# x's transposes two units ahead of their tile, the last values at the end of the projections

### What is the reference?

```python
xn = _layernorm(x)                                   # over 1024
q = _ln(silu(xn @ Wq))                               # per head of 64
kv = silu(xn @ Wkv)
k = _ln(kv[..., :C])                                 # per head of 64
v = kv[..., C:]
wp = silu(xn @ Wwin + bwin)
width, sharp = sigmoid(wp[..., :H]) * 8 + 0.5, sigmoid(wp[..., H:]) * 9.5 + 0.5
# 17 neighbours a token: k and v of 8 tokens on either side
attn = softmax(scores - (1 - sigmoid((width - rel) * sharp)) * 1e4)
a = silu((attn over v) @ Wout)
h = round8(gelu_pwl(round8(xn @ w1 + b1)))           # 4096 wide
return x + a + round8(h @ w2 + b2)
```

### What does the change do?

The transposes of x move from five units ahead of the tile's first unit to two, for tiles 4 to 14; its normalisation stays at seven. The list of units changes at its end: the values of tile 14 move behind the last key unit, so that three value units, tiles 14 and 15 and the halo, stand last. The statistics and the normalisation of tile 15 come two steps earlier, its transposes and those of the halo stay at steps 43 and 40.

```diff
         units = [(p, t) for p in range(3) for t in range(4)]
-        units += [(p, t) for t in range(4, 15) for p in range(3)]
-        units += [(1, 16), (0, 15), (3, 0), (1, 15), (2, 15), (2, 16)]
+        units += [(p, t) for t in range(4, 14) for p in range(3)]
+        units += [(0, 14), (1, 14), (1, 16), (0, 15), (3, 0), (1, 15), (2, 14), (2, 15), (2, 16)]
...
-        def x_at(i, lag):
-
-            return (i + lag) // 3 if (i + lag) % 3 == 0 and 4 <= (i + lag) // 3 <= 16 else None
+        def steps(lag, late):
+            at = [(late.get(k, 3 * k - lag), k) for k in range(4, 17)]
+            return {i: [k for j, k in at if j == i] for i in range(NU + 5)}
+
+        stats_at = steps(10, {16: 36})
+        dev_at = steps(7, {16: 38})
+        norm_at = steps(7, {16: 39})
+        turn_at = steps(2, {15: 40, 16: 43})
...
# SyncE
-                    if x_at(i, 7) is not None and x_at(i, 7) + 3 <= 16:
-                        x_load(x_at(i, 7) + 3)
+                    for k in norm_at[i]:
+                        if k + 3 <= 16:
+                            x_load(k + 3)
...
# VectorE
-                    if x_at(i, 10) is not None:
-                        x_stats(x_at(i, 10))
+                    for k in stats_at[i]:
+                        x_stats(k)
...
-                    if x_at(i, 7) is not None:
-                        x_norm(x_at(i, 7))
+                    for k in norm_at[i]:
+                        x_norm(k)
...
# ScalarE
-                    if x_at(i, 7) is not None:
-                        x_dev(x_at(i, 7))
-                    if x_at(i, 5) is not None:
-                        x_out(x_at(i, 5))
+                    for k in dev_at[i]:
+                        x_dev(k)
+                    for k in turn_at[i]:
+                        x_out(k)
...
# TensorE
-                    if x_at(i, 5) is not None:
-                        x_transposes(x_at(i, 5))
+                    for k in turn_at[i]:
+                        x_transposes(k)
```

More of the change, by code:

```diff
@@ L266, in build_nc @@
         for i in range(NU + 5):
-            if x_at(i, 5) is not None:
-                ev_x[x_at(i, 5)] = n_ev
+            for k in turn_at[i]:
+                ev_x[k] = n_ev
                 n_ev += 1
```

### What did one profiled run look like?

How to read it: one execution, slowest core, us unless ns; L and a number is a source line. 1 busy time by engine, 2 the same in 40 slices (tenths; PEclk the granted TensorE clock), 3 DMA queues, 4 the chain that set the end, 5 groups by cost and what they waited for, 6 DMA issues and landing times.

```text
span 932.5 us, 17545 instructions; the slowest of 8 cores (915.2 to 932.5 us)
## 1 busy us (share of the span) xinstructions
PE 785.6 (84%) x5808; PEld 382.2 (41%) x5808; DVE 653.8 (70%) x838; ACT 584.6 (63%) x819; POOL 373.4 (40%) x265
## 2 busy tenths in 40 slices
PE   0779889888933566867999799999999999999998
PEld 0334444444523555422333344434444444444443
DVE  2495588887759898334788665867887988886522
ACT  1485888888864566553777567667676776767300
POOL 1041132233278450415778643433344443444100
PEclk9989999999965555788999899999999999999999
DMA  8964334433249922795443442342523425233692
GB/s 173 190 98 110 69 91 114 95 91 67 59 87 138 176 71 71 117 172 145 142 136 137 159 121 73 98 130 78 169 70 93 149 76 167 72 120 96 186 343 102
DMA packets 80952, 113.06 MB, mean 121 GB/s; under 512 B 7744, under 2 KB 56896, under 8 KB 80608
## 3 DMA queue, kind: packets, MB, share of 16 engines
q1 hardware_dynamic: 62768, 83.48, 29.2%
q0 software_dynamic: 15072, 25.23, 18.5%
q10 hardware_dynamic: 3024, 3.24, 1.1%
HBM read 116.15 MB, written 29.39 MB: 156 GB/s over the span
## 4 chain that ended last, share of the span: by engine, by line
PE 38%; DMA 16%; POOL 2%; issue 1%; DVE 1%; SPq 0%; ACT 0%; DVEq 0%; POOLq 0%; ACTq 0%
PE PA L928 22%; PE PB L903 16%; DMA res<-xe 8%; DMA xe<-xm 4%; POOL xe L1069 2%; DMA out<-xe 2%; DMA xe<-res 2%; DMA w2t<-w2b 0%; DVE hm L1003 0%; DVE ghi L960 0%; PE PT L913 0%; SPq L817 0%; SPq L838 0%; DVE yo L994 0%; POOL ghi L1071 0%
## 5 line engine op out<-in xcount | busy, mean ns | idle before, releaser
L1071 POOL TENSOR_TENSOR ghi<-ghi,glo 128x512 f32<-128x512 f32 x128 | 191.5, 1496 | 201.8 <-ACT ghi L1045 201.8
L903 PE MATMUL PB<-xnT,w1t 128*128 128x512 bf16 x1024 | 247.7, 386 | 6.8 <-DVE hm L1003 5.1
L1027 ACT ACTIVATE ix<-PB,b1i 128x512 bf16<-128x512 f32 x128 | 88.0, 687 | 162.6 <-PE PB L903 103.5
L903 PEld LDWEIGHTS PB<-xnT,w1t 128*128 128x128 bf16 x1024 | 101.2, 99 | 133.3 <-issue 17.6
L1003 DVE SCALAR_TENSOR_TENSOR hm<-PB,b1s,ix 128x512 int32<-128x512 f32 x128 | 96.1, 751 | 82.2 <-ACT ix L1027 73.0
L960 DVE SCALAR_TENSOR_TENSOR ghi<-hm,ghi 128x512 f32<-128x512 int32 x128 | 131.4, 1027 | 27.1 <-POOL ghi L1071 26.8
L370 POOL TENSOR_TENSOR sv<-sv,bmean 128x1024 f32<-128x1024 f32 (+1 forms) x33 | 62.6, 1914 | 186.6 <-DVE bvar L419 186.6
L928 PE MATMUL PA<-w2t,hidA 128*128 128x512 bf16 x512 | 124.3, 385 | 4.1 <-DMA w2t<-w2b 4.1
L964 DVE SCALAR_TENSOR_TENSOR yq<-glo,ghi 128x512 int32<-128x512 f32 x128 | 98.0, 766 | 0.2
L1042 ACT ACTIVATE glo<-ix,cg 128x512 f32<-128x512 bf16 x128 | 90.8, 710 | 0.3
L1045 ACT ACTIVATE ghi<-ix,cg 128x512 f32<-128x512 bf16 x128 | 90.7, 709 | 0.0
(11 more groups left out here) (109 smaller groups left out, 1122.0 us busy)
## 6 DMA issues: line engine op xcount, KB each, us to landing
w2t<-w2b SPq DMA_DIRECT2D x100, 256.0 KB, 3.0
xr<-xm SPq DMA_DIRECT2D x16, 512.0 KB, 8.5
w2b<-w POOLq DMA_DIRECT2D x16, 512.0 KB, 6.5
w1t<-w POOLq DMA_DIRECT2D x8, 1024.0 KB, 18.8
xe<-xm SPq DMA_DIRECT2D x32, 256.0 KB, 3.0
res<-xe SPq DMA_DIRECT2D x32, 256.0 KB, 2.9
w2big<-w2b SPq DMA_DIRECT2D x14, 512.0 KB, 12.0
vw<-v_s SPq DMA_DIRECT2D x32, 192.0 KB, 3.6
```

The costliest lines, as they stand in the source:

```text
L903: ins = pe.matmul(ps1(g), w1t[:, (i // 4) * 4096 + kc * 512 + (i % 4) * 128:(i // 4) * 4096 + kc * 512 + (i % 4 + 1) * 128], xnT[:, kc * T ...
L1027: a.activation(ix[g % 3][:], ps1(g), AF.Identity, bias=b1i[:, g % FC:g % FC + 1], scale=1.0).then_inc(f_ix, 1)
L1071: gp.tensor_tensor(ghi[g % 3][:], ghi[g % 3][:], glo[g % 3][:], ALU.subtract).then_inc(f_dg, 1)
```

### How long did it take before?

| what | before |
|---|---|
| median of 3 runs | 930.46 us (929.67 to 933.77) |
| the profiled execution's own time | 934.02 us |
| its span on the slowest core | 932.5 us (cores 915.2 to 932.5) |
| TensorE busy, share of the span | 785.6 us, 84% |
| VectorE busy | 653.8 us, 70% |
| ScalarE busy | 584.6 us, 63% |
| busy in 100 to 180 us: TensorE / VectorE / ScalarE, of 80 us | 71.27 / 66.99 / 68.06 us |
| granted TensorE clock in 100 to 260 us | 1.00 |

### What was expected?

A loop through nearly full TensorE, VectorE and ScalarE was taken to set the tile period. Gains of 6 us (periods), 4 (start) and 2 (end) make 12 of 930.5 us, less 1 to 2 later: 920 us, between 912 and 929.

### Did it help?

Run time stayed within half a per cent, down by 0.44%.

The changed kernel takes 928.73 us (median of 20 runs, the lowest 922.73 us) against 932.09 us for the kernel before, run beside it (median of 20 runs, the lowest 929.67 us). The ratio is 0.9956, with a 95% interval of 0.9942 to 0.9971: about 4 us faster. In some runs the cores of one die show a lower granted clock and the run takes longer; the ratios leave these runs out and the medians do not, so a ratio need not be the quotient of two medians.

What follows compares the result with a forecast made beforehand.

Steps and rivals of the forecast that it cites:

- The period of a tile: Projection pipeline up to about 271 us: VectorE loses its 0.47 us wait and a little more, about 0.6 us a tile, 6 us.
- The start: First tiles: one 6.6 us wait for xn and VectorE's 4.3 us wait following from it; about 4 us should come back.
- The end: Before the last tile's transposes: a 3.62 us value unit moves into TensorE's 3.37 us gap; half to all counts, about 2 us.
- The change adds no work.: Projection pipeline: the change only puts transposes five units behind their normalisation, cutting the loop through the three engines, without added work.
- The gain passes through, less 1 to 2 us: Later stages wait only on this stage's end, so its 12 us pass through, less 1 to 2 us for DMA meeting other traffic.
- The way to slower: Query units have 0.5 us slack for xnT; ScalarE 1.2 us behind stalls TensorE 0.7 us a tile, about 937 us; slower: 0.06.

### Why was the prediction right in direction and three times too large?

The forecast was 920 us, 12 us won in this stage less 1 to 2 us later on. The time, 928.73 us, lies just inside the range of 912 to 929, but the gain is about 4 us, and a change within 0.5% had been given a chance of 0.15.

The main cause of the small gain is a collision that the change itself makes. With the transposes two units ahead, tile 14's fall on step 40, where the halo's stood already. Two transposes in a row then go through the two buffers of PT. The halo's waited 3.57 us for a buffer that ScalarE had still to empty, and the key unit behind them took 6.21 us near half clock instead of 3.62 us (4.88 to 6.28 us over the cores); VectorE in turn waited 5.12 us for that unit's activations. Between the query units of tiles 13 and 14 the kernel lost 8.4 us of the 10.6 us that it had won by then. When the halo's transposes alone were moved one step on, the kernel took 916.7 us, a ratio of 0.9871 to the kernel before, against 928.73 us and 0.9956 for the change as made. The projection stage then ended 11.3 us earlier than before the change, where 12 us were forecast; as made it ended 5.1 us earlier.

Point by point:

- **The period of a tile: 0.6 us over ten tiles.** Right. The period fell from 13.17 to 12.59 us: VectorE no longer waits 0.47 us for the key unit's activations, and its wait for ScalarE's root fell from 0.65 to 0.47 us. That is the wait that was to go and a little of those on ScalarE, as forecast; that VectorE's order of work then holds the stage fits these rows, but no run tests it. With the transposes put back to five units ahead and all else as changed, the wait for xn was back (22.6 us in all) and the kernel took 931.55 us, a ratio of 1.0003.
- **The start: 4 us.** Right: 3.6 us at the query unit of tile 4, and with the periods 10.6 us at that of tile 13, against 10 us forecast for the two terms.
- **The end: 2 us more.** This is the step that failed. The prediction took the end of the stage as a gap to be filled and the ten tiles as ten equal periods. It put at nothing, without a reason, what the halo's transposes, which keep their step 40, cost beside tile 14's, which move from step 37 to 40, and what tile 15's earlier statistics cost. What was weighed was right in itself: with the old order of units and the halo one step on, the stage ended 2.5 us later than with the new order. What was left out weighed 8.4 us the other way, in three units that took 13.0 us before and 21.4 us after. With the halo's transposes moved alone they took 16.2 us, so 5.2 us are the collision's. With tile 15's statistics and normalisation put back alone they took 19.6 us, so 1.8 us are theirs; the wait ahead of tile 14's transposes fell from 2.74 to 1.06 us, and the kernel's ratio stayed at 0.9953. Both were not put right together, so the last 1.4 us stay open.
- **"The change adds no work."** True of instructions, and not of time: 16 matmuls near half clock took 6.21 us instead of 3.62 us.
- **The gain passes through, less 1 to 2 us.** Not decided. From the first scores to the end the cores took 651.7 us in the mean before and 654.0 us after, each in one profiled execution. In the four other kernels that were measured, which differ from the change in the projection stage alone, the same stretch took 649.1 to 650.9 us, 3 to 5 us less than in the change. Why is not known, and so the 2.3 us between before and after say little.
- **The way to slower**, a query unit that waits for xnT because its transposes come only two units ahead, did not come: in the trace of the changed kernel the query units follow the transposes and units before them without a wait for xnT from 60 us on.

TensorE's clock in the changed kernel was 1.00 from 100 to 205.8 us, then TensorE was busy for 1.90 of 8.20 us, and the next 6 us had a mean of 0.55, between the levels of 2.4 and 1.2 GHz and near the lower. The Trainium skill says of this on the page "TensorE: Matmul & The Clock Gate", under "What's actually happening", that "the default state is throttled, and activity releases the throttle"; the trace agrees, as the unit after the slow one took 3.62 us again at a clock of 1.00.

### What carries over to other kernels?

When a recurring step is shifted, write out for every step, and above all for the last ones, which other uses of the same buffers fall on it: with two buffers, two uses in a row make the second wait for a copy that another engine has queued behind other work. A single exception in a schedule, here the 16-row halo, can take back what nine regular periods won. Read the gain at several points along the stage: it was 10.6 us at one unit and 2.2 us three units later, which names the place at once.

### What was not expected of the hardware?

A stall on TensorE can be followed by a slow unit, so that it costs more than its own length. After 6.3 us of waits in two pieces (2.74 and 3.57 us) with one set of eight transposes between them, the next 16 matmuls took 6.21 us instead of 3.62 us. The length of a wait alone does not decide it. With the halo's transposes moved one step on, the same 16 matmuls followed a wait of 2.73 or 2.74 us on all eight cores: on five they took 4.83 to 5.30 us, on three 3.62 us at a granted clock of 1.00. With the transposes put back to five units ahead, a wait of 2.20 us ahead of the halo's transposes was followed by a unit of 5.31 us on six cores and of 3.63 us on two. What sets the cores apart, no run here shows.
